# A second pair of accumulation banks for the first twelve MLP tiles, with a new written order

## Chip, cores and metric

The kernel runs on all 8 cores of one Trainium2 chip. Each core works on 4 of the 32 batches and none waits for another. The metric is the device time of the slowest core, in microseconds. Each core has TensorE (matmul), VectorE (DVE), ScalarE (ACT), GpSimd (POOL) and the queue of SyncE (SP), each with its own instruction stream; they meet by semaphores.

## What is computed

Two transformer layers on x of shape (32, 256, 128) in float32. Cut to what matters:

```python
xn = layernorm(x)
x = x + attn0(xn) + moe(xn)      # 16 heads of 8, position slopes; base MLP + top-2 of 8 experts
xn = layernorm(x)
x = x + attn1(xn) + dense(xn)    # 16 heads, position bias; dense = xn @ CB.T * SCB/127 + bias
# MLP: gu = x @ wgu; y = (silu(gu[:, :352]) * gu[:, 352:]) @ wd
# expert weights: softmax over 8, the best two, renormed
```

## The kernel before

A core's 1024 tokens are 8 token tiles of 128. An MLP tile n is 128 tokens through one MLP. Tiles 0 to 7 are the base MLP. Tiles 8 to 30 are expert tiles: tokens are sorted by expert on the device, each expert has as many tiles as its tokens need, and a tile's weights and tokens are picked by index.

The stages of an MLP tile are named in the code and below:
- `xtile` (from tile 8): TensorE transposes the gathered tokens, ScalarE copies them out of a shared bank.
- `gate`, `up` (L944): TensorE, nine matmuls of float16 halves each, into the banks `ps_gate` and `ps_up`.
- `tanh` (L609): ScalarE, on `ps_gate`.
- `gate_g` (L845): VectorE, (tanh + 1) times `ps_gate`, into `gated`. `gate_u` (L852): VectorE, `gated` times `ps_up`, into `a`.
- `down` (L954): TensorE, six matmuls, into a shared bank; `y`: VectorE (tiles 0 to 7) or ScalarE (from tile 8) takes it out.
- `w_copy` (L546) and `x_gather` (L555): GpSimd copies a tile's weights to `w_tile` and gathers its tokens.

`weights` and `w_high` split the weights of each MLP into float16 halves on ScalarE and GpSimd. `router`, `route`, `ranks`, `slots`, `experts`, `mix_weights` and `inverse` find each token's experts and places; `e2` is ScalarE's part of it. Most of this is VectorE's. `squares`, `bias` and `dense_w` prepare the square weights of a layer.

Attention of one layer and batch (l, b): `qk` and `v` project; `split_qk` splits q and k and writes them to DRAM; `strips` loads them back as strips of 32 rows; `max` (16 per batch, L981, into the two banks of `ps_max`) and `exp` (16 per batch, L981, into the two banks of `ps_exp`) are the same scores in two layouts. VectorE reduces the first to row maxima (L839), `maxT` brings these into the strips, ScalarE takes exponentials of the second (L626). `pv` (L995), `norm_ctx`, `ctxT` and `out` finish a batch. `strips` of a batch waits until the last `exp` matmul of two batches before is done. `y_gather` and `mix` add the experts' outputs.

All orders are written out. `ORDER` holds for each engine the list of its stages, as `gate.0.0.7` for kind, layer, batch and number; a program outside chose them. `TURNS` gives for each stage with a shared bank which of four banks it takes: two of its own, and `ps_gate` and `ps_up` once the last tile is through. All waits are derived from these lists. The eight PSUM banks are two of `ps_max`, two of `ps_exp`, `ps_gate`, `ps_up` and two shared.

A `gate` waits until `gate_g` of the tile before has read `ps_gate`, an `up` until `gate_u` of the tile before has read `ps_up`.

## Time and profile before

| what | us |
|---|---|
| median of 3 runs | 245.56 (244.94 to 246.23) |
| the profiled execution | 243.83 |
| its span on the slowest core (core 3) | 242.0 |
| TensorE busy | 200.9 (83%) |
| VectorE busy | 166.3 (69%) |
| ScalarE busy | 139.6 (58%) |
| GpSimd busy | 107.5 (44%) |

The profile is of one execution; its times start at the first instruction of the core. PE is matmul, PEld the load of weights. A line names the instruction's source line in the kernel before, its output and inputs, and, in brackets, how long the engine sat idle before it and what ended that.

### The profile page before, as it was taken

How to read it: one execution, taken by the hardware profiler on the slowest of the kernel's cores; microseconds unless marked ns; L12 is line 12 of the kernel's file. 1: busy time of each engine (PE TensorE's matmuls, PEld its weight loads, DVE VectorE, ACT ScalarE, POOL GpSimd, SP SyncE). 2: the span in 40 equal slices, each digit the busy share in tenths (PEclk: the TensorE clock that was granted, in tenths of full speed). 3: DMA queues.
4: the chain of work that ended last, by engine and by line, in shares of the span. 5: the costliest groups of instructions: out<-in, count | busy, mean ns of one | idle time of the engine just before them, and what ended most of it. 6: DMA issues, size and time to landing. Idle time of an engine off the chain costs nothing.

```text
span 242.0 us, 5742 instructions; the slowest of 8 cores (234.9 to 242.0 us)
## 1 busy us (share of the span) xinstructions
PE 200.9 (83%) x2106; PEld 143.9 (59%) x2106; DVE 166.3 (69%) x390; ACT 139.6 (58%) x300; POOL 107.5 (44%) x108
## 2 busy tenths in 40 slices
...
GB/s 121 284 309 312 270 127 73 23 14 170 112 81 56 47 47 44 61 126 16 44 37 11 91 15 93 114 34 88 99 48 20 93 65 64 26 24 23 3 22 22
DMA packets 26685, 20.13 MB, mean 83 GB/s; under 512 B 2609, under 2 KB 24625, under 8 KB 26658
## 3 DMA queue, kind: packets, MB, share of 16 engines
...
## 4 chain that ended last, share of the span: by engine, by line
PE 58%; DVE 17%; ACT 7%; issue 6%; DMA 4%; POOL 3%; SPq 2%; another core or an unknown queue 1%; POOLq 1%; DVEq 0%; ACTq 0%
PE shared L954 10%; PE ps_exp L981 9%; PE ps_max L981 8%; PE ps_gate L944 7%; PE ps_up L944 7%; PE ps_gate L995 5%; DVE row_max L839 5%; ACT prob L626 5%; DMA k_strips<-scratch 3%; SPq L474 2%; DVE a L852 2%; DMA x_in<-x 1%; PE shared L1020 1%; POOL w_tile L546 1%; DVE xn L754 1%
## 5 line engine op out<-in xcount | busy, mean ns | idle before, releaser
L839 DVE TENSOR_REDUCE row_max<-ps_max 128x2 f32<-128x512 f32 x128 | 81.8, 683 | 16.3 <-PE ps_max L981 15.6
L626 ACT ACTIVATE prob<-ps_exp 128x512 f32<-128x512 f32 x128 | 71.4, 597 | 10.6 <-PE ps_exp L981 9.8
L981 PE MATMUL ps_exp<-q_strips,k_strips 128*128 128x256 f16 x256 | 45.8, 274 | 4.0 <-ACT prob L626 2.5
L981 PE MATMUL ps_max<-k_strips,q_strips 128*128 128x256 f16 x256 | 45.8, 274 | 3.8 <-DMA k_strips<-scratch 2.0
L546 POOL COPY w_tile<-w_all 128x1152 uint32 x23 | 26.2, 1144 | 14.7 <-PE shared L954 9.0
L609 ACT ACTIVATE tanh<-ps_gate 128x384 f32<-128x384 f32 x31 | 15.2, 492 | 28.8 <-PE ps_gate L944 27.1
L981 PEld LDWEIGHTS ps_exp<-q_strips,k_strips 128*128 128x128 f16 x256 | 20.4, 97 | 17.3 <-ACT prob L626 10.7
L981 PEld LDWEIGHTS ps_max<-k_strips,q_strips 128*128 128x128 f16 x256 | 20.0, 97 | 16.9 <-DVE row_max L839 9.4
L555 POOL DMA_INDIRECT xt<-x_all,x_index x23 | 22.6, 981 | 10.3 <-PE shared L926 5.6
L845 DVE SCALAR_TENSOR_TENSOR gated<-tanh,ps_gate 128x384 f32<-128x384 f32 x31 | 17.0, 549 | 12.5 <-ACT tanh L609 12.5
L570 POOL DMA_INDIRECT early<-y_slots,slot_u x16 | 15.4, 960 | 21.6 <-ACT prob L626 12.1
L852 DVE SCALAR_TENSOR_TENSOR a<-gated,ps_up 128x384 f32<-128x384 f32 x31 | 17.1, 550 | 7.1 <-PE ps_up L944 3.7
L954 PE MATMUL shared<-w_tile,a 128*128 128x128 f32 x132 | 19.7, 286 | 0.9 <-DVE a L852 0.4
L995 PE MATMUL ps_gate<-prob,V 128*32 128x256 f32 x288 | 18.2, 383 | 0.0
L954 PEld LDWEIGHTS shared<-w_tile,a 128*128 128x128 f32 x132 | 16.4, 191 | 3.1 <-DVE a L852 2.2
L944 PE MATMUL ps_gate<-xt,w_tile 128*128 128x128 f16 x207 | 15.3, 219 | 1.8 <-POOL w_tile L546 1.1
L944 PE MATMUL ps_up<-xt,w_tile 128*128 128x128 f16 x207 | 15.3, 219 | 1.4 <-issue 0.9
L514 POOL TENSOR_TENSOR w_all<-prob,w_all 128x768 f16<-128x768 f32 x9 | 14.8, 1659 | 0.4 <-ACT w_all L587 0.3
L944 PEld LDWEIGHTS ps_gate<-xt,w_tile 128*128 128x128 f16 x207 | 12.5, 98 | 3.8 <-POOL w_tile L546 2.2
L616 ACT ACTIVATE y_sb<-shared 128x128 f32<-128x128 f32 x22 | 6.2, 280 | 14.0 <-PE shared L954 13.5
L944 PEld LDWEIGHTS ps_up<-xt,w_tile 128*128 128x128 f16 x207 | 12.8, 98 | 2.2 <-issue 1.3
L525 POOL TENSOR_TENSOR qk<-qk 128x512 f16<-128x512 f32 x8 | 9.2, 1158 | 10.8 <-DVE qk L878 10.8
(193 smaller groups left out, 291.7 us busy)
## 6 DMA issues: line engine op xcount, KB each, us to landing
...
```

Of the source, the lines that this page charges most:

```text
L546: nc.gpsimd.tensor_copy(w_tile[n % W_SLOTS][:, :].bitcast(u32), w_all[:, 1:MLPS, :][:, bass.ds(expert, 1), :].bitcast(u32).rearrange("p e ...
L555: pool.indirect_dma_start(xt[n % X_SLOTS][:, :], None, x_all, bass.IndirectOffsetOnAxis(x_index[:, k:k + 1], 0)).then_inc(x_gathered[n % X ...
L570: pool.indirect_dma_start(y_choice[b][:, HID * n:HID * (n + 1)], None, y_slots, bass.IndirectOffsetOnAxis(slot_u[:, column:column + 1], 0) ...
L609: nc.scalar.activation(tanh_sb[n % 2][:, :], ps_gate[:, 0:FT * 128], ACT.Tanh, scale=0.5 / GU_SCALE).then_inc(tanh_done.sem, 1)
L626: nc.scalar.activation(prob[:, u, t, j], ps_exp[:, n % 2], ACT.Exp, scale=1.0 / SIGMA).then_inc(exp_used.sem, 1)
L839: nc.vector.tensor_reduce(row_max[p][:, t, PAIRS * j + 2 * u:PAIRS * j + 2 * u + 2], ps_max[:, n % 2], axis=AX.X, op=ALU.max).then_inc(max ...
L845: nc.vector.scalar_tensor_tensor(gated[n % 2][:, :], tanh_sb[n % 2][:, :], 1.0, ps_gate[:, 0:FT * 128], op0=ALU.add, op1=ALU.mult).then_in ...
L852: nc.vector.scalar_tensor_tensor(a32[n % 2][:, :], gated[n % 2][:, :], 0.5 / GU_SCALE ** 2, ps_up[:, 0:FT * 128], op0=ALU.mult, op1=ALU.mu ...
L944: last = nc.tensor.matmul(bank[:, 128 * f:128 * f + 128], weights_of(n, w_half, (side * FT + f) * 128), moving[:, x_half, :], start=(k == ...
L954: last = nc.tensor.matmul(shared[TURN[here]][:, 0:HID], a32[n % 2][:, 128 * f:128 * f + 128], down[:, 128 * f:128 * f + 128], start=(f == ...
L981: last = nc.tensor.matmul(bank[:, n % 2, i, :], stationary, moving, start=True, stop=True)
L995: last = nc.tensor.matmul(bank[32 * c:32 * c + 32, 0:SEQ], V[p][:, pair, ODD * k:ODD * k + 32], prob[:, u, t, j, i, :], start=(t == 0 and ...
```

## The change

For tiles below 12 (`PAIRED`), odd tiles take the two banks of `ps_exp` as gate and up bank; even tiles and all from 12 on keep `ps_gate` and `ps_up`. `gate` and `up` of a tile up to 12 wait for the reader of the tile two before, from 13 on for that of the tile before. `tanh`, `gate_g` and `gate_u` read the tile's own pair. The first `exp` matmul waits until `gate_u` 11 is done.

```diff
+PAIRED = 12
+        def glu_bank(side, n):
+            if n < PAIRED and n % 2:
+                return ps_exp[:, side].rearrange("p i q -> p (i q)")
+            return ps_up if side else ps_gate
...
-                    side, bank, full = (0, ps_gate, gate_full) if kind == "gate" else (1, ps_up, up_full)
-                    if n:
+                    side, full = (0, gate_full) if kind == "gate" else (1, up_full)
+                    bank = glu_bank(side, n)
+                    held = n - 2 if n <= PAIRED else n - 1
+                    if held >= 0:
                         free, reader = (a_done, "gate_u") if side else (gated_done, "gate_g")
-                        pe.wait_ge(free.sem, free.at(reader, 0, 0, n - 1))
+                        pe.wait_ge(free.sem, free.at(reader, 0, 0, held))
...
+                        if (l, b, n) == (0, 0, 0):
+                            pe.wait_ge(a_done.sem, a_done.at("gate_u", 0, 0, PAIRED - 1))
```

All five lists in `ORDER` and the list `TURNS` are new. They hold the same stages in another order (82, 103, 287, 293 and 472 for SP, GpSimd, ScalarE, VectorE and TensorE). The core of it, TensorE from the start to tile 9, before and after:

```
xT.0.0.0 xT.0.3.0 router.0.0.0 bias.0.0.0 router.0.3.0 gate.0.0.0 up.0.0.0 xT.0.2.0 router.0.2.0 xT.0.1.0 gate.0.0.1 router.0.1.0 up.0.0.1
qk.0.1.0 gate.0.0.2 qk.0.0.0 ranks.0.0.0 gate.0.0.3 up.0.0.2 qk.0.2.0 down.0.0.0 inverse.0.0.0 up.0.0.3 gate.0.0.4 down.0.0.1 down.0.0.2
bias.1.0.0 gate.0.0.5 up.0.0.4 down.0.0.3 gate.0.0.6 up.0.0.5 down.0.0.4 up.0.0.6 gate.0.0.7 xtile.0.0.8 up.0.0.7 down.0.0.5 down.0.0.6
gate.0.0.8 up.0.0.8 xtile.0.0.9 down.0.0.7 gate.0.0.9
```

```
xT.0.0.0 xT.0.2.0 xT.0.3.0 bias.0.0.0 gate.0.0.0 router.0.2.0 gate.0.0.1 router.0.0.0 up.0.0.0 up.0.0.1 xT.0.1.0 router.0.3.0 router.0.1.0
up.0.0.2 qk.0.0.0 v.0.1.0 gate.0.0.2 up.0.0.3 v.0.0.0 qk.0.1.0 ranks.0.0.0 gate.0.0.3 gate.0.0.4 qk.0.2.0 down.0.0.0 down.0.0.1 gate.0.0.5
up.0.0.4 up.0.0.5 inverse.0.0.0 down.0.0.2 gate.0.0.6 down.0.0.3 down.0.0.4 up.0.0.6 gate.0.0.7 down.0.0.5 up.0.0.7 down.0.0.6 down.0.0.7
bias.1.0.0 xtile.0.0.8 xtile.0.0.9 gate.0.0.8 gate.0.0.9
```

VectorE after, from routing to tile 8 (before, `squares.1.0.0` stood between `gate_g.0.0.4` and `y.0.0.2`, `bias.1.0.0` and `dense_w.0.0.0` between tiles 5 and 7):

```
squares.0.0.0 route.0.0.0 gate_g.0.0.2 split_qk.0.0.0 mix_weights.0.0.0 slots.0.0.0 experts.0.0.0 gate_g.0.0.3
gate_u.0.0.2 gate_u.0.0.3 y.0.0.1 y.0.0.0 gate_g.0.0.4 inverse.0.0.0 gate_u.0.0.4 y.0.0.2 split_qk.0.1.0 y.0.0.3 gate_g.0.0.5 y.0.0.4
gate_u.0.0.5 gate_g.0.0.6 gate_u.0.0.6 y.0.0.5 gate_g.0.0.7 gate_u.0.0.7 y.0.0.6 y.0.0.7 squares.1.0.0 bias.1.0.0 dense_w.0.0.0 split_qk.0.2.0
gate_g.0.0.8
```

ScalarE after has `e2`, `qk.0.0.0`, `v.0.1.0`, `tanh.0.0.2` and `v.0.0.0` ahead of `weights.0.0.3`, and `squares.1.0.0 dense_w.0.0.0` ahead of `xtile.0.0.8`. On TensorE the first `exp` stands before `gate.0.0.23` (before: ahead of `gate.0.0.19`) and the last `exp` of that batch just ahead of `gate.0.0.28`, with 11 stages from there to `max.0.2.0`; `pv.0.1.0` stands behind `exp.0.1.15`; `out.1.0.0`, `v.1.3.0` and `norm_ctx.1.1.0` stand ahead of `max.1.3.0`; `pv.1.3.0` and `pv.1.3.1` ahead of `exp.1.3.8`.

## Rows read from the trace of the kernel before

**Rows 1.** The cores: span and mean granted TensorE clock.
```profile
core 3: 242.0 us, clock 0.967
...
die 1 (median of its cores): 235.9 us, clock 0.968
```

**Rows 2.** Stretches of core 3: busy time by engine, granted clock, DMA share, GB/s.
```profile
28.00:36.00 8.00, 3.88 (x40) 2.86 (x38) 7.59 (x21) 7.69 (x14) 7.73 (x7) 0.72 0.57 151
36.00:40.00 4.00, 2.76 (x31) 2.69 (x28) 3.51 (x10) 0.40 (x2) 2.87 (x3) 0.50 0.15 36
...
85.60:118.40 32.80, 30.39 (x366) 26.45 (x363) 22.64 (x41) 19.78 (x51) 18.82 (x18) 1.00 0.21 58
...
218.00:242.00 24.00, 17.62 (x193) 9.07 (x192) 4.48 (x10) 13.26 (x28) 0.00 (x0) 0.95 0.05 17
```

**Rows 3.** Timeline of VectorE, 20 to 42: start, duration, instruction, idle before it.
```profile
20.99 1.13 DVE L727 SCALAR_TENSOR_TENSOR wqkv<-wsq,wqkv 128x384 f16<-128x384 f32 x1
...
24.10 0.64 DVE L771 MAX8 top<-logit 128x8 f32<-128x8 f32 x8
...
28.83 0.21 DVE L790 TENSOR_TENSOR more<-shared,small 128x64 f32<-128x64 f32 x1
...
36.80 0.54 DVE L852 SCALAR_TENSOR_TENSOR a<-gated,ps_up 128x384 f32<-128x384 f32 x1
...
37.93 0.55 DVE L831 TENSOR_SCALAR den<-e 128x8 f32<-128x8 f32 x1
...
40.99 0.29 DVE L860 TENSOR_TENSOR acc<-shared,acc 128x128 f32<-128x128 f32 x1 [1.37 <-PE shared L954]
...
41.66 2.83 DVE L727 SCALAR_TENSOR_TENSOR wqkv<-wsq,wqkv 128x384 f16<-128x384 f32 x1
```

**Rows 4.** Waits of all engines, 20 to 56: total, times, longest.
```profile
PE ps_up L944 <- DVE a L852: 3.7, 4, 1.5
```

**Rows 5.** The chain that ended last, 46 to 50: start, what it adds.
```profile
46.41 1.39 PE shared L954 x6
47.79 0.94 PE ps_gate L944 x9
48.73 0.50 PE ps_up L944 x9
49.23 0.72 PE shared L954 x6
```

**Rows 6.** Timeline of TensorE, 35 to 56.
```profile
35.65 0.60 PE L1038 MATMUL shared<-tile_token,lane_hot 128*128 128x23 f16 x16 [0.49 <-ACT qk L649]
...
53.38 0.67 PE L944 MATMUL ps_gate<-xt,w_tile 128*128 128x128 f16 x9
...
55.37 0.66 PE L944 MATMUL ps_gate<-xt,w_tile 128*128 128x128 f16 x9
```

**Rows 7.** Timeline of GpSimd at 40.
```profile
40.74 3.31 POOL L546 COPY w_tile<-w_all 128x1152 uint32 x3
```

**Rows 8.** Waits of TensorE, 53 to 118.
```profile
PE ps_gate L944 <- POOL w_tile L546: 1.1, 3, 0.5
```

**Rows 9.** Timelines of the SP queue and of TensorE at the strip loads.
```profile
134.82 0.37 SPq L471 DMA_DIRECT2D q_strips<-scratch  x1
...
140.49 0.61 PE L981 MATMUL ps_max<-k_strips,q_strips 128*128 128x256 f16 x4 [0.71 <-DMA k_strips<-scratch]
...
208.34 0.61 PE L981 MATMUL ps_max<-k_strips,q_strips 128*128 128x256 f16 x4 [1.29 <-DMA k_strips<-scratch]
```

**Rows 10.** Timeline of ScalarE and TensorE in the tail.
```profile
229.32 1.09 ACT L626 ACTIVATE prob<-ps_exp 128x512 f32<-128x512 f32 x2 [0.45 <-PE ps_exp L981]
229.43 1.07 PE L995 MATMUL ps_gate<-prob,V 128*32 128x256 f32 x16
...
230.86 3.28 ACT L626 ACTIVATE prob<-ps_exp 128x512 f32<-128x512 f32 x6
```

**Rows 11.** Timeline of ScalarE at 127.
```profile
127.89 0.38 ACT L633 ACTIVATE pv_sb<-ps_gate 128x256 f32<-128x256 f32 x1 [2.20 <-remote]
```

More of the change, by code:

```diff
@@ L102 @@
[L102 to L103 removed]
+        rows.0.0.0 xT.0.0.0 weights.0.0.0 w_high.0.0.0 squares.0.0.0 xT.0.2.0 rows.0.2.0 rows.0.3.0 rows.0.1.0 xT.0.3.0 tanh.0.0.0 tanh.0.0.1
+        weights.0.0.1 w_high.0.0.1 xT.0.1.0 weights.0.0.2 w_high.0.0.2 e2.0.0.0 qk.0.0.0 v.0.1.0 tanh.0.0.2 v.0.0.0 weights.0.0.3 qk.0.1.0 w_high.0.0.3
@@ new lines @@
+        tanh.0.0.4 qk.0.2.0 weights.0.0.4 w_high.0.0.4 tanh.0.0.3 weights.0.0.5 w_high.0.0.5 weights.0.0.6 w_high.0.0.6 weights.0.0.7 w_high.0.0.7
+        weights.0.0.8 w_high.0.0.8 tanh.0.0.5 tanh.0.0.6 tanh.0.0.7 squares.1.0.0 dense_w.0.0.0 xtile.0.0.8 xtile.0.0.9 tanh.0.0.8 tanh.0.0.9
+        xtile.0.0.10 tanh.0.0.10 y.0.0.8 y.0.0.9 xtile.0.0.11 y.0.0.10 xtile.0.0.12 tanh.0.0.11 xtile.0.0.13 tanh.0.0.12 xtile.0.0.14 y.0.0.11
+        tanh.0.0.13 y.0.0.12 tanh.0.0.14 y.0.0.13 xtile.0.0.15 qk.0.3.0 tanh.0.0.15 y.0.0.14 xtile.0.0.16 tanh.0.0.16 xtile.0.0.17 y.0.0.15 xtile.0.0.18
@@ L104 @@
     """,
     "dve": """
-        pads.0.0.0 stats.0.0.0 aggr.0.0.0 norm.0.0.0 stats.0.1.0 aggr.0.1.0 xn.0.0.0 stats.0.3.0 stats.0.2.0 aggr.0.3.0 aggr.0.2.0 norm.0.1.0 xn.0.3.0
-        consts.0.0.0 router.0.0.0 xn.0.2.0 xn.0.1.0 router.0.3.0 slope_parts.0.0.0 router.0.2.0 gate_g.0.0.0 squares.0.0.0 gate_u.0.0.0 router.0.1.0
-        bias.0.0.0 gate_g.0.0.1 route.0.0.0 gate_g.0.0.2 split_qk.0.0.0 gate_u.0.0.1 slots.0.0.0 experts.0.0.0 gate_u.0.0.2 y.0.0.0 gate_g.0.0.3
-        mix_weights.0.0.0 inverse.0.0.0 split_qk.0.1.0 y.0.0.1 gate_g.0.0.4 squares.1.0.0 y.0.0.2 gate_u.0.0.3 split_qk.0.2.0 gate_g.0.0.5 gate_u.0.0.4
@@ L130 @@
-        norm_ctx.1.3.0 ctx_n.1.3.0 out.1.3.0
+        pads.0.0.0 stats.0.0.0 aggr.0.0.0 norm.0.0.0 stats.0.1.0 aggr.0.1.0 xn.0.0.0 stats.0.2.0 aggr.0.2.0 stats.0.3.0 aggr.0.3.0 norm.0.1.0 xn.0.2.0
+        xn.0.3.0 xn.0.1.0 consts.0.0.0 bias.0.0.0 slope_parts.0.0.0 router.0.0.0 router.0.2.0 gate_g.0.0.1 gate_g.0.0.0 router.0.3.0 gate_u.0.0.1
+        gate_u.0.0.0 router.0.1.0 squares.0.0.0 route.0.0.0 gate_g.0.0.2 split_qk.0.0.0 mix_weights.0.0.0 slots.0.0.0 experts.0.0.0 gate_g.0.0.3
+        gate_u.0.0.2 gate_u.0.0.3 y.0.0.1 y.0.0.0 gate_g.0.0.4 inverse.0.0.0 gate_u.0.0.4 y.0.0.2 split_qk.0.1.0 y.0.0.3 gate_g.0.0.5 y.0.0.4
@@ L131 @@
+        ctx_n.1.3.0 out.1.3.0
     """,
     "pe": """
-        xT.0.0.0 xT.0.3.0 router.0.0.0 bias.0.0.0 router.0.3.0 gate.0.0.0 up.0.0.0 xT.0.2.0 router.0.2.0 xT.0.1.0 gate.0.0.1 router.0.1.0 up.0.0.1
-        qk.0.1.0 gate.0.0.2 qk.0.0.0 ranks.0.0.0 gate.0.0.3 up.0.0.2 qk.0.2.0 down.0.0.0 inverse.0.0.0 up.0.0.3 gate.0.0.4 down.0.0.1 down.0.0.2
-        bias.1.0.0 gate.0.0.5 up.0.0.4 down.0.0.3 gate.0.0.6 up.0.0.5 down.0.0.4 up.0.0.6 gate.0.0.7 xtile.0.0.8 up.0.0.7 down.0.0.5 down.0.0.6
-        gate.0.0.8 up.0.0.8 xtile.0.0.9 down.0.0.7 gate.0.0.9 down.0.0.8 up.0.0.9 xtile.0.0.10 max.0.0.0 xtile.0.0.11 max.0.0.1 down.0.0.9 gate.0.0.10
@@ new lines @@
+        up.0.0.2 qk.0.0.0 v.0.1.0 gate.0.0.2 up.0.0.3 v.0.0.0 qk.0.1.0 ranks.0.0.0 gate.0.0.3 gate.0.0.4 qk.0.2.0 down.0.0.0 down.0.0.1 gate.0.0.5
+        up.0.0.4 up.0.0.5 inverse.0.0.0 down.0.0.2 gate.0.0.6 down.0.0.3 down.0.0.4 up.0.0.6 gate.0.0.7 down.0.0.5 up.0.0.7 down.0.0.6 down.0.0.7
+        bias.1.0.0 xtile.0.0.8 xtile.0.0.9 gate.0.0.8 gate.0.0.9 up.0.0.8 xtile.0.0.10 up.0.0.9 gate.0.0.10 down.0.0.8 up.0.0.10 down.0.0.9 max.0.0.0
+        xtile.0.0.11 down.0.0.10 xtile.0.0.12 gate.0.0.11 max.0.0.1 max.0.0.2 up.0.0.11 xtile.0.0.13 max.0.0.3 gate.0.0.12 up.0.0.12 max.0.0.4
```

178 lines of the change are left out of this document (85 added, 93 removed).

## Prediction

> **What bounds the kernel now.** I read the cores first [rows 1]: the time is set by cores 0 to 3, and the profile shown is of core 3. Its execution took 243.83 us around a span of 242.0; the median of the runs shown is 245.56, that is 1.73 more. Every term below is a difference in the span, laid on the median at the end. A change within 0.5% (1.2 us) is about what a measurement of this kernel can't tell from none.
>
> Then the stretches [rows 2]. They show TensorE busy in most of the span, but not evenly. In 85.6 to 118.4, the second half of the expert tiles, it is busy 30.39 of 32.8 us. Earlier it is different: 3.88 us of 8 in 28 to 36 and 2.76 of 4 in 36 to 40, with a granted clock of 0.72 and 0.50. VectorE is busy for 7.59 of the 8 us in 28 to 36: that is the routing arithmetic. At the end, 218 to 242, TensorE is down to 17.62 of 24. So the start is bounded by a chain through VectorE, with TensorE starved and slow behind it; the middle by TensorE's own work; the last 24 us by a chain through TensorE, ScalarE and VectorE.
>
> The timeline of VectorE [rows 3] gives the start. Routing begins at 24.10, the slots at 28.83, and the gate product after it is only at 36.80. In that time TensorE may write no new gate tile beyond the one open: its waits [rows 4] name VectorE's second product (`a`, L852) as what it waited for before `up`, 3.7 us in 4 waits. The chain of waits [rows 5] shows both paces side by side: the six matmuls of a `down` add 1.39 us at 46.41 and 0.72 at 49.23, the nine of a `gate` 0.94 at 47.79 and those of an `up` 0.50 at 48.73. That is the 1.2 GHz level against the 2.4 GHz level. For `gate` and `up` alike I count 0.96 and 0.50.
>
> **The second pair, tiles 0 to 7.** Total work hardly changes (the same 472 stages on TensorE); only what may run early does.
> - Start. Before routing VectorE now also has `gate_u` 1 and 0, but these fall into its waits for `router`. `squares` layer 0 (1.13 us [rows 3]) moves behind the last `router`, whose matmuls I place at 23.1. Routing then starts at about 24.3. `mix_weights` (three instructions from 37.93 on, 0.9) is now ahead of the slots in place of `gate_u` 1 (0.5). Slots start near 29.4 and the first product behind them near 37.4, 0.6 later than before.
> - What TensorE has done by then: `gate` 3, 4, `up` 2, 3, `down` 0, 1 and both early `v`. Before, `up` 3, `gate` 4 and `down` 1 were open at 36.8, that is 0.96 + 0.96 + 1.39 = 3.3 us at the slow pace. ScalarE's weight conversions run later, since `e2` and three other copies go ahead of them; I put their end at 39.2, GpSimd's last subtraction at 40.9 and the first gather's end at 43.3. Its tile is wanted at 49, so 5.7 us cover it.
> - From 37.9 TensorE runs at the slow pace `gate` 5, `up` 4, `up` 5, `inverse` (0.6 [rows 6]), `down` 2, `gate` 6: 4 x 0.96 + 0.6 + 1.39 = 5.8, to 43.7. With no wait of 1.5 us between (before, `squares` layer 1 held VectorE for 2.83 us at 41.66 [rows 3] and the next `up` behind it) I take the fast pace from there: five `down`, two `up`, one `gate`: 5 x 0.72 + 3 x 0.50 = 5.1. `down` 7 ends near 48.9, against 55.4 before, when `gate` 9 follows it [rows 6].
> - The border. In the new order `squares` and `bias` of layer 1 stand on VectorE behind `y` 7, and ScalarE has `dense_w` ahead of `xtile` 8. So between `down` 7 and `gate` 8 lies a chain: `y` 0.3, `squares` 1.1, `bias` 0.7, `dense_w` 0.35, `xtile` 0.4, 2.85 in all. `gate` 8 starts near 51.75 and `gate` 9 near 52.25, against 55.37. Not done yet at that point, unlike before, are `up` 8 and `xtile` 10 (0.5 + 0.1). Gain 55.37 - 52.25 - 0.6 = **2.5 us**.
> - Bounds. If TensorE stays slow until `down` 7, the second part takes 5 x 1.39 + 3 x 0.96 = 9.8 instead of 5.1, 4.7 more: a loss of 2.2. At best VectorE's waits between 36.8 and 54.67 go, eight of them with 5.2 us in all, the first and longest 1.37 [rows 3]: gain 5.2.
>
> `squares` took 2.83 us beside the three `w_tile` copies of GpSimd at 40.74 [rows 7], and 1.13 at 20.99. In the new order only `w_copy` 8 to 10 remain near, and I place them, one gather each between, before 48.9; so I take 1.1, with 2.83 as the other bound. The Trainium skill, "SBUF — State Buffer", section "Who interferes with whom", has it that a VectorE instruction with two SBUF inputs contends with a GpSimd instruction that reads SBUF; `squares` has two such inputs, and the two rows agree. By that rule one copy at the border would cost 1.7 us more.
>
> **Tiles 8 to 30.** From 12 on the old single pair holds again, and the first block of exponentials must wait until tile 11 is read. It moves from before `gate` 19 to before `gate` 23, so there is no new wait; the maxima of batch 1 take its place. In 85.6 to 118.4 ScalarE is busy 19.78 of 32.8 us [rows 2] with fifteen of the sixteen exponentials of batch 0; in the new order all sixteen (0.55 each [rows 10]) fall between `gate` 23 and 28, in half that time, so its room of 13 us over 32.8 shrinks to about 2 over 16. Nearest rows: the three waits of `gate` for `w_tile` copies, 1.1 us [rows 8], could go; the 2 us of room could be lost. I take +0.5 (bounds -1.1, +2).
>
> **Strips.** A strip load goes out when its buffers' last exponential is in, and the next maxima wait for it: from 134.82 to 140.49 for layer 0, batch 3, and up to 208.34 for layer 1, batch 3, with TensorE idle 0.71 and 1.29 [rows 9]. In the new order `pv` 1.0 stands inside the first gap (5.8 us of work instead of 4.8), and `out`, `v` and `norm_ctx` of layer 1, batches 0, 3 and 1, inside the second (0.45 + 0.34 + 0.44 = 1.2 more). Terms -0.7 and -1.2. Batch 2's load, at 101.25 with 13 us of cover, now gets 5.8 us for a need of about 6: +0.3. Bounds of the three together -2.0 and +1.
>
> **The tail.** Before, exponentials 8 and 9 of the last batch came between its first two `pv`; ScalarE had them at 229.32, and from 230.86 the next six took 3.28 us without a gap, to 234.14 [rows 10]. Now both `pv` come first, and exponential 8 reaches ScalarE near 230.4 with eight of 0.55 to go: 234.8. Term +0.7 (bounds 0, +1). The wait of 2.2 us at ScalarE ahead of 127.89 [rows 11] has no releaser that an order moves; I leave it, bound -2.2.
>
> **Sum.** -2.5 + 0.5 - 0.7 - 1.2 + 0.3 + 0.7 = -2.9 us: 240.9 for an execution like the profiled one, and 242.7 us on the median.
>
> **Rivals.**
> - The border stalls (slower). For it: the chain crosses engines five times, TensorE has only `bias` and two transposes meanwhile, and gaps of 1 to 2 us stand ahead of the slow groups in 28 to 48. Against: it is shorter than the routing gap. If `squares` meets a copy the chain is 1.7 longer, and TensorE, after such a gap, takes `gate` 8 to 10 and `up` 8 to 10 at the slow pace as it did behind the routing gap (6 x 0.46 = 2.8): +4.5, 247.2 us. It decides from 4.1 on (2.9 + 1.2). Chance 0.20.
> - The banks give nothing (same). For it: `gate` and `up` wait for products, and VectorE, at 7.59 of 8, makes them; a second bank doesn't make it faster. Against: from 36.8 to 54.67 it waits 5.2 us. Then the first term is 0: 245.2 us. Chance 0.20. The Trainium skill, "TensorE: Matmul & The Clock Gate", section "HAM oscillation — how this bites in real kernels", reports a kernel in which PSUM double-buffering brought no further gain once TensorE was kept at work; by that the change would end here. In this trace TensorE is not kept at work before 53.4, which speaks against it.
> - The fast pace holds from 37.9 and VectorE's waits all go: first term -5.2 for -2.5, 240.0 us. For it: tiles 5 to 7 no longer alternate with one bank pair. Against: the routing gap itself stays. Chance 0.18.
> - The forecast: 0.42, its own range 241.2 to 244.3.
>
> Range 239.8 to 246.9. Faster: 0.18 and nearly all of 0.42, less a little: 0.57. Same: 0.16 of the second rival, 0.03 of the forecast, 0.02 of the first: 0.21. Slower 0.22.
>
> **What the profile of the changed kernel would show.** First product behind the slots at 37 to 38; `down` 7's end at 48 to 50 (if past 53, the pace stayed low and the first term is wrong); `gate` 9 near 52; `squares` layer 1 near 1.1 (if 2.8, the first rival); no wait ahead of the maxima of layer 1, batch 3, and below 0.5 ahead of layer 0, batch 2; in the last batch, ScalarE idle about 1 us ahead of exponential 8. Wrong would make it: a lower pace after the border, or a gain at `gate` 9 that is gone by tile 30.

## The result, and the profile after

The changed kernel is slower. In the first measurement it took 250.31 us (median of 4 runs, 248.54 to 250.95) against 245.25 for the kernel before beside it: a ratio of 1.0184 (95% interval 1.0106 to 1.0263). In a second measurement, with more runs, it was 247.75 against 245.40, a ratio of 1.0127 (1.0081 to 1.0173). The forecast was 242.7 us and its range ended at 246.9; both medians lie above it. Medians of times are over all executions of a kernel, while ratios, their intervals and the die medians quoted for a kernel's repeated executions leave out those in which the chip's second, slower state disturbed a die.

To read the cores one must know that the median core of one die ends behind that of the other in the executions of every kernel, mostly by 5 to 9 us; which die it is varies. So stages are compared below within the quicker and within the slower die.

The cores of the profiled execution (248.54 us; span 246.7 on core 5):

```profile
core 2: 236.5 us, clock 0.969
...
core 5: 246.7 us, clock 0.954
...
die 0 (median of its cores): 236.1 us, clock 0.973
die 1 (median of its cores): 243.5 us, clock 0.965
```

In [rows 1] the slower die had core 3 at 242.0, and the quicker one a median of 235.9. The quicker die has gained nothing, and the slower one lost.

Core 5 by stretches, columns as in [rows 2]:

```profile
28.00:36.00 8.00, 4.11 (x56) 3.47 (x54) 7.55 (x23) 7.90 (x15) 6.84 (x5) 1.00 0.60 150
36.00:40.00 4.00, 2.57 (x25) 2.60 (x26) 3.13 (x9) 3.94 (x6) 4.00 (x4) 0.57 0.21 53
...
44.00:48.00 4.00, 3.82 (x47) 3.57 (x45) 2.52 (x7) 0.00 (x0) 3.45 (x4) 1.00 0.54 100
48.00:53.40 5.40, 3.07 (x13) 2.85 (x14) 2.48 (x8) 0.90 (x2) 1.81 (x2) 0.70 0.05 12
53.40:66.00 12.60, 11.49 (x115) 10.49 (x115) 6.09 (x13) 5.02 (x14) 7.83 (x8) 0.72 0.17 48
```

The clock is back at 1.00 in 44 to 48, as forecast, and falls a second time: 0.70 in 48 to 53.4, where TensorE is busy 3.07 of 5.4 us, and 0.72 in the 12.6 us behind. TensorE's timeline of that core shows what stands there:

```profile
50.33 1.65 PE L964 MATMUL shared<-w_all,a 128*128 128x128 f32 x6 [2.51 <-DVE a L860]
51.77 0.63 PE L1019 MATMUL shared<-wsq,small 128*128 128x128 f32 x2
52.34 1.22 PE L1021 MATMUL shared<-row_one,ones_one 1*128 1x128 f32 x4
53.35 0.63 PE L1023 MATMUL shared<-row_one,ones_one 1*128 1x128 f32 x2
54.65 0.59 PE L934 MATMUL shared<-half_consts,xt 128*128 128x128 f16 x4 [0.67 <-DVE brow L732]
55.55 1.12 PE L954 MATMUL ps_gate<-xt,w_tile 128*128 128x128 f16 x9 [0.31 <-issue]
56.46 1.17 PE L954 MATMUL ps_exp<-xt,w_tile 128*128 128x128 f16 x9
```

The first row is `down` 7, the next three are `bias` of layer 1, then `xtile` 8 and 9, `gate` 8 and `gate` 9. `bias`, 2.2 us at this clock, stands between `down` 7 and everything that follows, and what follows waits for VectorE's copy of it. On this core the clock had fallen already when `down` 7 began (1.65 us, against 0.94 on core 2): TensorE had waited 2.51 us for VectorE ahead of it, in a standstill whose rows the last section has, so here the chain did not bring the clock down (it is at 0.50 from 50.2 on) but runs at the low one. On core 2, of the quicker die, the same rows are:

```profile
49.21 0.94 PE L964 MATMUL shared<-w_all,a 128*128 128x128 f32 x6 [0.34 <-DVE a L860]
49.98 0.39 PE L1019 MATMUL shared<-wsq,small 128*128 128x128 f32 x2
...
52.00 0.40 PE L934 MATMUL shared<-half_consts,xt 128*128 128x128 f16 x4 [0.78 <-DVE brow L732]
52.80 0.66 PE L954 MATMUL ps_gate<-xt,w_tile 128*128 128x128 f16 x9 [0.39 <-issue]
53.30 0.67 PE L954 MATMUL ps_exp<-xt,w_tile 128*128 128x128 f16 x9
```

There `gate` 8 starts 2.65 us after `down` 7's end at 50.15; on core 5 it is 3.6 (51.98 to 55.55). So the chain is as long as it was priced (2.85) where the clock holds, and the clock does not hold on five of the eight cores (on all eight in the repeat): their records show half clock between 49 and 60 for 3.4 to 10.2 us. `squares`, forecast at 1.1, took 0.55 on core 5:

```profile
52.22 0.55 DVE L735 SCALAR_TENSOR_TENSOR wqkv<-wsq,wqkv 128x384 f16<-128x384 f32 x1
```

But it took 2.28 on core 1 and 0.84 to 1.02 on four more, and in the repeat 1.66 to 2.22 on five of eight cores. On all ten it ends 0.42 or 0.43 us behind a copy of GpSimd.

The strips, and what took their place. In the page's list of groups, the weight loads of the maxima of the kernel before and then after (busy, mean ns, idle before them, what ended most of it):

```profile
L981 PEld LDWEIGHTS ps_max<-k_strips,q_strips 128*128 128x128 f16 x256 | 20.0, 97 | 16.9 <-DVE row_max L839 9.4
```

```profile
L994 PEld LDWEIGHTS ps_max<-k_strips,q_strips 128*128 128x128 f16 x256 | 19.1, 98 | 18.7 <-DVE row_max L847 15.5
```

and TensorE where the strips of layer 1, batch 3, are first used, which answers to the last line of [rows 9]:

```profile
212.67 0.60 PE L994 MATMUL ps_max<-k_strips,q_strips 128*128 128x256 f16 x4
...
213.90 0.28 PE L994 MATMUL ps_max<-k_strips,q_strips 128*128 128x256 f16 x1 [0.64 <-DVE row_max L847]
```

The waits of TensorE for strips are gone, both of them. Instead its weight loads wait longer for VectorE's `row_max`, 15.5 us in all and not 9.4; their whole idle time went from 16.9 to 18.7.

The tail on ScalarE, which answers to [rows 10]:

```profile
234.23 0.38 ACT L641 ACTIVATE pv_sb<-shared 128x256 f32<-128x256 f32 x1 [1.02 <-PE shared L1008]
234.52 4.36 ACT L634 ACTIVATE prob<-ps_exp 128x512 f32<-128x512 f32 x8
```

ScalarE idles 1.02 us ahead of exponential 8, and then has eight exponentials to go without a gap.

**Where the time went.** From VectorE's and ScalarE's instructions, which the trace has complete, I took seven stages of every profiled kernel, as medians over the four cores of the quicker and of the slower die. The marks are the ends of the second products of tiles 7 and 9 (VectorE), of the copies of the second `pv` of layer 0, batch 1, and of layer 1, batch 0 (ScalarE), and of exponentials 7 and 15 of the last batch (ScalarE). Times in us:

| kernel | die | to tile 7 | to tile 9 | to L0 b1 | to L1 b0 | to exp 7 | to exp 15 | to the end | span |
|---|---|---|---|---|---|---|---|---|---|
| before | quicker | 54.1 | 4.4 | 75.6 | 51.7 | 36.3 | 5.5 | 7.9 | 235.9 |
| before | slower | 53.3 | 4.4 | 80.7 | 52.9 | 35.8 | 5.5 | 7.9 | 240.8 |
| changed, first | quicker | 48.4 | 7.0 | 75.0 | 53.1 | 37.8 | 5.9 | 8.2 | 236.1 |
| changed, first | slower | 50.0 | 8.8 | 81.1 | 52.5 | 37.8 | 5.9 | 7.9 | 243.5 |
| changed, repeat | quicker | 47.5 | 9.2 | 75.3 | 53.3 | 37.8 | 5.9 | 8.0 | 236.5 |
| changed, repeat | slower | 48.9 | 9.1 | 80.6 | 53.0 | 37.8 | 5.9 | 8.2 | 243.4 |

The new order reaches tile 7 some 3.3 to 6.6 us earlier, gives 2.6 to 4.8 back between tiles 7 and 9 (part of it is work of tile 8 that the kernel before has done by then), and loses 1.5 to 2 more in layer 1 and 0.4 in the tail.

### The profile page after: what moved, and what is told of

It is laid out like the page before. It is cut to its first block, busy times and chain, and to the rows that moved or that the text cites. A ratio compares the mean times of both kernels' runs of the same rounds, so it can differ in the third digit from the quotient of the medians.

```text
span 246.7 us, 5743 instructions; the slowest of 8 cores (234.9 to 246.7 us)
## 1 busy us (share of the span) xinstructions
PE 206.7 (84%) x2106; PEld 148.1 (60%) x2106; DVE 164.8 (67%) x390; ACT 140.7 (57%) x300; POOL 107.6 (44%) x108
## 4 chain that ended last, share of the span: by engine, by line
PE 63%; DVE 14%; ACT 6%; issue 5%; POOL 4%; another core or an unknown queue 3%; DMA 2%; POOLq 1%; SPq 0%; DVEq 0%
PE ps_max L994 12%; PE ps_exp L994 9%; PE shared L964 6%; PE ps_gate L954 5%; PE ps_up L954 4%; DVE row_max L847 4%; PE shared L1008 4%; PE ps_gate L1008 4%; ACT prob L634 3%; PE ps_up L1008 3%; PE ps_exp L954 3%; POOL w_tile L554 2%; DMA x_in<-x 2%; PE shared L934 2%
## 5 line engine op out<-in xcount | busy, mean ns | idle before, releaser
L634 ACT ACTIVATE prob<-ps_exp 128x512 f32<-128x512 f32 x128 | 72.3, 598 | 10.3 <-PE ps_exp L994 7.2
L994 PE MATMUL ps_max<-k_strips,q_strips 128*128 128x256 f16 x256 | 47.9, 277 | 2.7 <-DVE row_max L847 2.1
L994 PEld LDWEIGHTS ps_max<-k_strips,q_strips 128*128 128x128 f16 x256 | 19.1, 98 | 18.7 <-DVE row_max L847 15.5
L994 PEld LDWEIGHTS ps_exp<-q_strips,k_strips 128*128 128x128 f16 x256 | 21.5, 98 | 14.3 <-ACT prob L634 7.9
L853 DVE SCALAR_TENSOR_TENSOR gated<-tanh,ps_gate 128x384 f32<-128x384 f32 x25 | 13.8, 551 | 11.0 <-ACT tanh L617 9.8
L617 ACT ACTIVATE tanh<-ps_gate 128x384 f32<-128x384 f32 x25 | 12.3, 490 | 15.4 <-PE ps_gate L954 14.6
L860 DVE SCALAR_TENSOR_TENSOR a<-gated,ps_up 128x384 f32<-128x384 f32 x25 | 13.8, 550 | 4.7 <-PE shared L964 1.6
L954 PE MATMUL ps_up<-xt,w_tile 128*128 128x128 f16 x189 | 14.5, 223 | 1.2 <-DVE a L860 1.1
L954 PEld LDWEIGHTS ps_up<-xt,w_tile 128*128 128x128 f16 x189 | 12.2, 100 | 2.2 <-POOL w_tile L554 1.3
L1028 PE MATMUL shared<-small,xn 128*128 128x128 f32 x8 | 2.5, 431 | 12.0 <-DVE xn L762 12.0
```

The lines of the kernel that those rows point to most:

```text
L634: nc.scalar.activation(prob[:, u, t, j], ps_exp[:, n % 2], ACT.Exp, scale=1.0 / SIGMA).then_inc(exp_used.sem, 1)
L853: nc.vector.scalar_tensor_tensor(gated[n % 2][:, :], tanh_sb[n % 2][:, :], 1.0, glu_bank(0, n)[:, 0:FT * 128], op0=ALU.add, op1=ALU.mult). ...
L860: nc.vector.scalar_tensor_tensor(a32[n % 2][:, :], gated[n % 2][:, :], 0.5 / GU_SCALE ** 2, glu_bank(1, n)[:, 0:FT * 128], op0=ALU.mult, o ...
L954: last = nc.tensor.matmul(bank[:, 128 * f:128 * f + 128], weights_of(n, w_half, (side * FT + f) * 128), moving[:, x_half, :], start=(k == ...
L994: last = nc.tensor.matmul(bank[:, n % 2, i, :], stationary, moving, start=True, stop=True)
```

## The experiments

Each was timed beside the kernel before (medians of it from 244.64 to 245.40 us), and cuts through the orders were made where both orders have the same stages behind them on each engine. All but one are written on the changed kernel's code, so they have the second pair.

### The changed kernel again

No edit.

> The changed kernel once more, unchanged, beside the kernel before. Theory 1, the loss belongs to the new program and to one die only: 249 to 251 us, with the four cores of one die at 234 to 238 and those of the other at 241 to 249, and stalls of 1.5 to 2.4 us that both ScalarE and VectorE show at once on the slower die. Theory 2, it was chance of that chip or launch: 244 to 247 us and no such stalls.

Measured: 247.75 us, ratio 1.0127 (1.0081 to 1.0173). The loss comes back, with the other die as the slower one; the time lies between the two theories. The long stalls of theory 1 come back too, and on the slower die alone. In 46 to 50 us VectorE stands still for 1.5 to 1.8 us on three cores of that die in each of the two profiles, and for 0.8 on the fourth in the first; the profile names no instruction that ended it (`<-remote`). More follow, of 0.9 to 2.4 us, near 90, 130 and 172. On the quicker die there is none of them. They are not the whole of the loss: in the executions of this launch the quicker die, which has none, ends at 236.6 against 234.6 with the kernel before, 2.0 us later, and the slower at 243.1 against 241.5. What they cost the slower die no run isolates.

### The banks alone

The order and the turns of the kernel before, on the code of the changed one:

```diff
 ORDER, TURNS: as before
+PAIRED = 12
+held = n - 2 if n <= PAIRED else n - 1
+if n < PAIRED and n % 2: return ps_exp[:, side]...
```

> The order of before, with the second pair of banks for the first twelve tiles and nothing else changed. Theory 1, an order that was laid out for one pair can use little of the second (the waits of gate and up for products were 3.7 us in 4 waits, most of them behind the routing, where VectorE's own order sets the time): -0.3 to -1.5 us against before, 244 to 245. Theory 2, the banks themselves cost something (two tiles' products now meet the exponentials' banks): +1 us or more. Theory 3, the banks are the whole gain of the start (2.5 us at gate 9): 243 or less.

> The order of before with the second pair for twelve tiles once more, for an interval. Theory 1, the banks alone are worth 2 to 3.3 us (the earlier look gave 242.07 against 245.40; the second window of half clock, at 44 to 51 with the kernel before, is gone on most cores): 242 to 243.2. Theory 2, it was a good draw of the clock: 244.5 or more.

Measured: 242.07 us beside 245.40 (4 runs), and in five rounds 242.51 beside 244.64, ratio 0.9929 (0.9862 to 0.9997). The first of these has four executions, from 239.63 to 244.00. The banks with the old order gain 1.7 us by that ratio and 2.1 to 3.3 by the medians; that alone beats both kernels. Core 1 of the first of the two profiles, by stretches:

```profile
40.00:44.00 4.00, 4.00 (x44) 3.75 (x44) 3.40 (x10) 0.83 (x2) 3.62 (x3) 0.99 0.54 82
44.00:48.00 4.00, 4.00 (x60) 3.97 (x58) 3.18 (x12) 0.81 (x2) 3.07 (x4) 1.00 0.09 23
```

TensorE has no gap in 40 to 48 and runs at full clock. Core 4 of the kernel before, in the same place:

```profile
40.00:44.00 4.00, 3.33 (x26) 2.92 (x25) 3.42 (x3) 0.59 (x2) 3.82 (x5) 0.84 0.33 84
44.00:48.00 4.00, 3.11 (x23) 3.08 (x24) 2.74 (x11) 0.00 (x0) 1.87 (x2) 0.59 0.11 33
```

Gaps, and a second drop to half clock at 44 to 51, which seven of its eight cores have. The timelines of VectorE and GpSimd show what divides the cores that gained from those that did not. Core 6 of the banks-alone kernel, one of two that did not gain, and core 0, which did (for each core VectorE's `squares` of layer 1, then GpSimd's three copies):

```profile
41.78 3.77 DVE L730 SCALAR_TENSOR_TENSOR wqkv<-wsq,wqkv 128x384 f16<-128x384 f32 x1
...
41.82 3.31 POOL L549 COPY w_tile<-w_all 128x1152 uint32 x3
```

```profile
41.11 0.55 DVE L730 SCALAR_TENSOR_TENSOR wqkv<-wsq,wqkv 128x384 f16<-128x384 f32 x1
...
41.46 3.59 POOL L549 COPY w_tile<-w_all 128x1152 uint32 x3
```

In the eight profiles of kernels with the second pair and the old start (64 cores), `squares` starts before the first copy on all. Where it is at least 0.31 us ahead it takes 0.55 us (29 cores); where it is 0.30 us ahead or less it takes 3.76 to 4.03 and ends 0.42 us behind the third copy, on every one (35 cores). Tile 7's mark is at 47.4 to 51.0 on the first and 51.1 to 54.0 on the second; the second drop of the clock is on none of the first and on 19 of the second.

A short `squares` does not yet mean that VectorE is through without a stall. On 14 of those 29 cores another instruction meets the copies, the cast of `split_qk` three stages later, with 2.59 to 3.04 us against 0.42 quiet. Tile 7's mark has a median of 49.3 us where neither is held up (15 cores), 50.5 where the cast is (14) and 52.4 where `squares` is (35).

In the kernel before all eight collide (2.82 to 4.03), as the row of 2.83 in [rows 3] with that of [rows 7] already said. There it starts from 0.91 us behind the first copy to 0.30 ahead of it; with the second pair it starts earlier against the copies, and on 6, 4 and 5 of 8 cores in the three profiles of the banks alone it is far enough ahead.

### `squares` behind the copies, and among them

Three kernels change where `squares` meets the copies; a fourth is the banks alone again. In each of the three one word of VectorE's order moves:

```diff
-dve: gate_g.0.0.4 squares.1.0.0 y.0.0.2 gate_u.0.0.3 split_qk.0.2.0 gate_g.0.0.5 gate_u.0.0.4 y.0.0.3
+dve: gate_g.0.0.4 y.0.0.2 gate_u.0.0.3 split_qk.0.2.0 gate_g.0.0.5 gate_u.0.0.4 y.0.0.3 squares.1.0.0
 "inside" instead: gate_g.0.0.4 y.0.0.2 squares.1.0.0 gate_u.0.0.3
```

> The kernel before, one pair of banks, with one edit: squares of layer 1 on VectorE stands behind y 3 instead of ahead of y 2, that is past GpSimd's three copies. Theory 1, the collision is the whole: squares takes 0.5 to 1.1 us, the second product of tile 7 ends at 50 to 51.5 in place of 53 to 54, the second window of half clock is rarer, and the kernel is 2 to 3 us faster than before, 242 to 243. Theory 2, the banks are what gains: squares short, but tile 7 still past 52.5, and the time within 1 us of before.

> The same edit with the second pair for twelve tiles. Theory 1 (collision alone counts): as the one-pair kernel with the edit, 242 to 243, and 0.5 to 1 us better than the banks alone, since no core collides. Theory 2 (both count and add up): 241 or less, tile 7 at 49 or earlier.

> The second pair for twelve tiles, with squares one stage later, behind y 2, so that it starts while GpSimd's copies run. Theory 1 (collision): squares takes 2 to 3.5 us on every core, tile 7 ends past 51.5, and the gain of the banks is mostly gone: 243.8 to 245. Theory 2 (banks): 242 to 243.

> The banks alone on the order of before, a third time, as the kernel the other three are read against: 242 to 243, with squares at 0.55 us on 4 to 7 of 8 cores.

| kernel | median us | ratio (95% interval) | `squares`, us | second drop of the clock | to tile 7, quicker and slower die |
|---|---|---|---|---|---|
| one pair, `squares` late | 242.89 | 0.9904 (0.9870 to 0.9939) | 0.54 or 0.55 on all | 0 of 8 | 52.0, 52.6 |
| banks, `squares` late | 241.85 | 0.9868 (0.9818 to 0.9917) | 0.54 on all | 0 of 8 | 50.9, 51.6 |
| banks, `squares` inside | 243.12 | 0.9941 (0.9905 to 0.9978) | 3.19 to 3.90 on all | 4 of 8 | 52.3, 53.1 |
| banks alone | 242.54 | 0.9902 (0.9867 to 0.9937) | 0.55 on 5, 3.91 to 4.00 on 3 | 3 of 8 | 50.8, 50.4 |

VectorE and GpSimd of core 5 with banks and `squares` late:

```profile
43.24 2.60 DVE L881 CAST qk<-qk 128x512 f16<-128x512 f32 x1
...
46.89 0.54 DVE L730 SCALAR_TENSOR_TENSOR wqkv<-wsq,wqkv 128x384 f16<-128x384 f32 x1
...
42.24 3.31 POOL L549 COPY w_tile<-w_all 128x1152 uint32 x3
```

The kernel before with that one word moved, and no second pair, gains 1.0%, 2.4 us: as much as the banks alone. The banks with `squares` held up on all cores gain 0.6%, 1.4 us. Both edits together gain 1.3%, 3.2 us, the lowest median of the study and faster than both kernels that were compared; the interval overlaps that of the banks alone. So each theory had half of it, and the details missed: with one pair tile 7's mark is at 52.0 and 52.6 and not at 50 to 51.5, and with `squares` inside 243.12 us is less than the 243.8 of theory 1.

The first row of the last fence shows that the late kernels do not get rid of the stall: with `squares` out of the way the cast of `split_qk` meets the copies. It takes 2.60 to 3.31 us on all eight cores with the banks, and 2.78 to 3.23 on seven of eight with one pair (1.65 on the other), against 0.42 to 0.50 in the kernel before and with `squares` inside. What changed is what stands behind the stall. With `squares` held up, `gate_u` 3 is behind it and ends 4.4 us (before) and 4.2 us (inside) after the start of the first copy, in the median of the cores. With the cast held up it is ahead of it and ends after 0.8 us (one pair) and 0.7 (banks), and `gate_u` 4 after 4.5 instead of 6.3 and 5.5. That the gain comes from these two products is what the rows suggest; no run moves them apart from `squares`. To have `squares` ahead of `gate_u` 3 when the copies come costs 1.8 us with the banks (0.9941 against 0.9868) and 2.4 without; what the stall itself costs no run shows, as none is without one on all cores. The banks are worth 1.4 us where `squares` is held up everywhere, and 0.9 where it is late; the intervals of that last pair overlap.

### Front new, back new

> New order and banks up to the second product of the probabilities of layer 0, batch 1 (the start, all 31 tiles and two batches of layer 0), the order of before from the projection's transposes of layer 1, batch 0, on. Theory 1, the loss on the slower die comes from the order of the first 130 us: 247 to 250 us. Theory 2, it comes from the later batches and the tail: 242 to 244 us, the gain of the start kept. The quicker die should end 1 to 2 us earlier than with the kernel before by either.

> The complement: order of before up to the projection's transposes of layer 1, batch 0, the new order from there to the end (with it the gap for the strips of layer 0, batch 3, and layer 1, batch 3, and the tail). Theory 1 (loss in the first 130 us): 245 to 247 us, that is +0 to +1.5 for the tail. Theory 2 (loss in the later batches and the tail): 248 to 251 us.

Both have the second pair, so they are measured against the banks alone (die medians of the launch: quicker 231.4, slower 237.7, of two executions). The new front gives 234.2 and 241.2, also of two, that is 2.7 and 3.5 more (its median time, 248.46 of 4 runs from 244.46 to 253.32, is too scattered to lean on; the quicker die does not end the expected 1 to 2 us ahead of the kernel before, at 234.6). The new back gives 235.5 and 241.6, 4.1 and 3.9 more, with 245.41 us, ratio 0.9976 (0.9929 to 1.0022). Some of the latter is `squares` held up, on four of its eight cores against two. So both halves of the new order cost, and what the banks gain pays for about one of the two. The single theories, that all the loss lies in one half, both fell.

### The border undone, and the border alone

In the changed kernel, the preparation of layer 1's weights goes back among tiles 3 to 6:

```diff
 dve:  y.0.0.3 + squares.1.0.0 ... gate_u.0.0.5 + bias.1.0.0 ... gate_u.0.0.6 + dense_w.0.0.0
-dve:  y.0.0.7 squares.1.0.0 bias.1.0.0 dense_w.0.0.0 split_qk.0.2.0
+dve:  y.0.0.7 split_qk.0.2.0
 pe:   down.0.0.4 + bias.1.0.0
 act:  squares.1.0.0 ahead of tanh.0.0.5, dense_w.0.0.0 ahead of tanh.0.0.7
```

> The changed kernel with the preparation of layer 1's weights (squares, bias, dense_w of layer 1 on VectorE, ScalarE and TensorE) taken out from between tile 7 and tile 8 and put among tiles 3 to 6, as the kernel before has it; all else as changed. Theory 1, the chain at the border leaves TensorE idle and costs the fast clock behind it: the window of half clock at 50 to 58 goes, the second product of tile 9 ends 2 to 4 us earlier (52 to 54 after a start at 0, where the routing index is out at 37), and the kernel is 2 to 4 us faster than the changed one, about 244 to 246. Theory 2, the loss of the first 130 us lies in the order of tiles 8 to 30: less than 1 us faster than the changed one, and the gain at tile 9 is gone by tile 30.

Measured: 245.15 us, ratio to before 1.0029 (0.9990 to 1.0068); the changed kernel's was 1.0127. That is 2.4 us less. The quicker die, which has no standstills in either kernel, is at 233.5 in its executions, 3.1 us less than with the changed kernel; the slower is at 241.0, 2.0 less. Core 5's stretches are at full clock, where the changed kernel had 0.70 and 0.72:

```profile
48.00:53.40 5.40, 2.79 (x29) 2.24 (x26) 3.54 (x8) 0.92 (x3) 2.52 (x3) 1.00 0.05 12
53.40:66.00 12.60, 11.57 (x149) 10.46 (x147) 8.35 (x16) 6.21 (x16) 9.58 (x10) 1.00 0.37 92
```

No core has half clock between 44 and 130. From tile 7 to tile 9 it is 5.0 and 5.4 us instead of 7.0 to 9.2; tile 7 itself comes 0.5 to 2.6 us later (50.1, 50.5), since the preparation is now in front of it. Theory 1 held for the time, while tile 9 ends at 55.1 and 55.9 and not at 52 to 54. TensorE is idle in 48 to 53.4 here too (busy 2.79 of 5.4), and the clock did not fall.

The other way round, that part of the new order alone on the order of before:

```diff
 pe:   down.0.0.7 + bias.1.0.0 xtile.0.0.8 xtile.0.0.9 gate.0.0.8 up.0.0.8
 dve:  y.0.0.7 + squares.1.0.0 bias.1.0.0 dense_w.0.0.0 gate_g.0.0.8 gate_u.0.0.8
 act:  tanh.0.0.7 + squares.1.0.0 dense_w.0.0.0
```

> The same kernel (order of before, banks for twelve tiles) with one part of the new order alone: the preparation of layer 1's weights stands between tile 7 and tile 8 on TensorE, VectorE and ScalarE, and tile 8 behind it. Theory 1, the chain at the border (idle TensorE, then the slow clock on tiles 8 to 10): second product of tile 9 ends 4 to 8 us behind that of tile 7 plus the work moved, in place of 4.4, a window of half clock at 50 to 57, and 2 to 4 us over the kernel without it. Theory 2, the border costs nothing where tiles 3 to 7 run freely because of it: within 0.7 us.

Measured: 248.54 us, ratio 1.0200 (1.0138 to 1.0262), against 0.9929 for the banks alone beside it: 6.6 us for this one part by the ratios, 6.0 by the medians, where theory 1 had 2 to 4, although `squares` takes 0.55 on all its cores. From tile 7 to tile 9 it is 11.1 and 10.5 us instead of 4.4. Part of that is the work of tile 8 that is now behind tile 7. TensorE of core 7, from `down` 7 on:

```profile
52.66 0.94 PE L959 MATMUL shared<-w_all,a 128*128 128x128 f32 x6 [0.15 <-DVE a L855]
53.98 0.49 PE L1014 MATMUL shared<-wsq,small 128*128 128x128 f32 x2 [0.38 <-DVE acc L863]
...
56.62 0.27 PE L929 MATMUL shared<-half_consts,xt 128*128 128x128 f16 x2 [1.07 <-ACT xt L609]
56.74 0.66 PE L949 MATMUL ps_gate<-xt,w_tile 128*128 128x128 f16 x9
...
60.42 0.94 PE L959 MATMUL shared<-w_tile,a 128*128 128x128 f32 x6 [1.45 <-issue]
```

Half clock between 53 and 65 is there on five of eight cores, and not on this one, which sets the time. What it has is another instruction held up, on VectorE ahead of tile 8's products:

```profile
56.23 2.98 DVE L734 SCALAR_TENSOR_TENSOR w_dense<-small,w_dense 128x128 f16<-128x128 f32 x1 [0.38 <-ACT w_dense L596]
59.14 0.54 DVE L848 SCALAR_TENSOR_TENSOR gated<-tanh,ps_gate 128x384 f32<-128x384 f32 x1
```

This is `dense_w`, 2.98 or 2.99 us on all eight cores, beside a gather and `split_qk`'s subtractions on GpSimd (55.82 to 59.05 on this core). It takes 0.28 or 0.29 on every core of the kernel before and of the changed kernel. `tanh` 8 was through at 57.93, so `gate_g` 8 waited some 1.2 us more for it. So the 6.0 us are not a price of the border in the changed kernel: its chain is in them, and the clock on five cores, but also a hold-up that the changed kernel does not have. Besides, four of these cores have half clock at 46 to 52 although `squares` is not held up; on all eight the cast of `split_qk` is, with 2.60 to 3.31 us.

### The new front with the border mended

The two edits above together: the new order up to layer 0, batch 1, its border as in the first of them; the order of before behind.

> The new order of the start and the expert tiles, but with the preparation of layer 1's weights among tiles 3 to 6, and the order of before from layer 1, batch 0, on; banks for twelve tiles. Theory 1, once the border is mended the new start is worth no more than the banks alone: within 1 us of them, 242 to 243.5. Theory 2, what the new order starts early (tile 7's second product 2 us earlier) is kept: 240 to 241.

Measured: 244.19 us (7 runs), ratio 1.0031 (0.9965 to 1.0098), above both theories and 1.7 us over the banks alone in that launch (242.51, ratio 0.9929; the intervals overlap). Its die medians are 231.4 and 239.8, those of the banks alone 232.1 and 239.0: 0.7 less on the quicker die, 0.8 more on the slower. Theory 2 fell: no gain of the new front is left beyond what the banks give. Whether it still costs something these runs can't tell.

### Tail, middle, and a lump

> Banks for the first twelve tiles, the order of before up to the last step of the products of layer 1, batch 0, and the new order from there to the end (the maxima of batch 2 on, so both late batches and the tail). Measured against the same banks with the order of before alone (242.07, 3.3 us faster than before). Theory 1, the tail costs 1.7 us by the end minus the last maximum (22.4 before, 24.0 to 24.2 in the new order): 243.5 to 244.2. Theory 2, the back's 3.3 us come from the middle batches: 242 to 242.5.

> Banks for the first twelve tiles and the order of before, but the new order between the projection's transposes of layer 1, batch 0, and the products of layer 1, batch 0 (the third strips of layer 0 lie at its beginning). Theory 1 (tail 1.7, middle 1.6 of the back's 3.3): 243.2 to 244. Theory 2 (the strips' gap shrinks by 0.7 as forecast): 241 to 242.

Measured: tail 246.66 us, ratio 1.0054 (1.0005 to 1.0103); middle 245.45, ratio 1.0016 (0.9967 to 1.0066), both above both theories. Part of the excess can be `squares`, held up for 3.8 to 4.0 us on seven of the tail's eight cores and on five of the middle's, with the same start as the banks alone; how much was not measured. So I take the parts from the stages instead:

| from L1 b0 to exp 7, quicker and slower die | us |
|---|---|
| before | 36.3, 35.8 |
| banks alone (three profiles) | 36.3, 35.6; 35.7, 35.5; 35.5, 35.7 |
| middle new | 37.1, 37.4 |
| tail new; back new; changed (two profiles) | 37.8 in all |
| lump | 37.0, 37.0 |

The two late batches of the new order cost 1.5 to 2.3 us ahead of exponential 7, and the last exponentials 0.4 (5.9 instead of 5.5).

For the lump, `v`, `norm_ctx`, `dense` and `ctxT` stand ahead of the maxima instead of among them:

```diff
-pe: qk.1.3.0 exp.1.1.0 max.1.2.0 max.1.2.1 dense.1.3.0 ... v.1.2.0 ... norm_ctx.1.0.0 ...
+pe: v.1.2.0 norm_ctx.1.0.0 qk.1.3.0 dense.1.3.0 max.1.2.0 exp.1.1.0 ctxT.1.0.0 max.1.2.1 ...
```

> The same kernel with another part of the new order alone: in layer 1 the values, the transposes of the context and the residual (v 1.2, norm_ctx 1.0, dense 1.3, ctxT 1.0, v 1.3, norm_ctx 1.1) stand in a lump ahead of the maxima of batches 2 and 3 in place of between them. Theory 1, these small stages filled TensorE's waits for VectorE's maxima, and in a lump they hold up VectorE's chain of maxima, which then sets the pace: from the copy of the second product of layer 1, batch 0, to exponential 7 of the last batch 36.5 to 38 us in place of 35.9, and 0.5 to 2 us over the kernel without it. Theory 2, the lump covers the load of the last strips (2.5 us of waits in the order of before) and gains: 35 us or less there, 0.5 to 1.2 us under the kernel without it.

Measured: 243.88 us, ratio 0.9987 (0.9922 to 1.0053), 1.4 over the banks alone, with `squares` held up on six of its cores against four; the stage, which that does not touch, takes 37.0 us, 0.7 to 1.5 more. So the lump costs what theory 1 said, but not shown is why: TensorE's weight loads wait for `row_max` no longer than without it,

```profile
PEld ps_max L989 <- DVE row_max L842: 5.5, 20, 0.9
```

against 6.7 us in 24 waits for the banks alone in the same stretch, and 9.9 in 33 for the changed kernel. The waits for `row_max` in the changed kernel come from something else in its late batches that I did not isolate.

### More tiles on the second pair

`PAIRED = 18` with the order of before.

> The order of before, with the second pair for the first 18 tiles in place of 12 (the first block of exponentials waits for the product of tile 17 then). Theory 1, what the second pair gains is the start's clock (no second window of half clock at 44 to 51) and ends there: within 0.5 us of the same order with twelve tiles, 242. Theory 2, every tile gains from it: 1 us faster than that, 241 or less.

Measured: 245.10 us of 4 runs from 241.28 to 254.11, too scattered; its dies are at 232.7 and 239.6, those for twelve tiles at 231.4 to 232.1 and 237.7 to 239.0. No further gain shows.

## Why the prediction was wrong

- **The banks.** That they gain is right, and "the banks give nothing" (0.20) fell: 0.9 to 1.4 us by themselves, 1.7 to 3.3 with what they do to `squares`. The forecast never priced them against the old order; it would have found that the old order with them is faster than the new one.
- **Routing and the first product.** Forecast 37.4; on core 5 it starts at 36.75, and `gate` 5, which waited for it, at 37.43. `down` 7's end, forecast 48.9: 50.15 on core 2, 51.98 on core 5. The fast pace came at 44.63 on core 5, forecast 43.7. `gate` 9, forecast 52.25, starts at 53.30 on core 2 and 56.46 on core 5.
- **Start term, -2.5: the first step that failed.** At the second product of tile 9 the quicker die is 2.6 us earlier than before in the first profile and 1.8 in the repeat, but the slower one, which sets the time, is 0.9 later and level (58.6 and 57.7 against 57.7). The bare chain had its length, 2.65 us at full clock against 2.85. What failed is "I take 1.1" for `squares` and the fast pace for `gate` 8 to 10 behind the chain. This is the first rival, "the border stalls", to which I gave 0.20, in both its parts: `squares` meets copies on five cores in each profile (0.84 to 2.28 us in the first, 1.66 to 2.22 in the repeat), and the clock falls on five and on eight, though on core 5 of the first before the chain begins. Its price of 4.5 compares with the 2.4 us that undoing the border gave; the 6.0 of the border alone in the old order have the hold-up of `dense_w` in them. Besides, `bias` on TensorE, 1.3 us at full clock and 2.2 at half, is on the chain; the forecast named it as what TensorE has to do meanwhile. And the slower die has the standstills of 1.5 to 1.8 us ahead of `down` 7 on three of its cores, which the quicker one has not and the forecast neither.
- **The same term from the other side.** [Rows 3] and [rows 7] have the 2.83 us of `squares` ending 0.44 behind the three copies, and the text said so. But it took as the quiet case the 1.13 us of layer 0, where the quiet duration is 0.55, so that 2.3 us are lost and not 1.7. And it took them as a risk of the new order, and as something that the new order takes out of the start, and did not ask what the old order would gain if `squares` stood elsewhere. One word moved gives 2.4 us, though not by ending the stall: the cast of `split_qk` has it then, behind `y` 2 and `gate_u` 3.
- **Tiles 8 to 30, +0.5.** From tile 9 to the end of layer 0, batch 1: -0.6 and -0.3 on the quicker die, +0.4 and -0.1 on the slower. About nothing.
- **Strips, -1.6 together: the second step that failed, with the wrong sign.** The waits for strips went, as said. But from layer 0, batch 1, to exponential 7 of the last batch the changed kernel takes 90.9 and 91.1 us on the quicker die and 90.3 and 90.8 on the slower, against 88.0 and 88.7 before: +1.6 to +3.1. The waits of 0.71 and 1.29 us [rows 9] were priced as path and their going as gain; the stages that fill them were taken from among the maxima, where they had filled other gaps. The lump shows one such move and its 0.7 to 1.5 us, though not by which wait; the rest of the stretch stays open.
- **Tail, +0.7.** From exponential 7 to 15 it is +0.4 in all five profiles with the new tail, with 1.02 us of idle ahead of exponential 8, forecast about 1.
- **ScalarE's wait of 2.2 us [rows 11]**, left in the sum. In all thirteen profiles with the old order of that stretch, ScalarE waits 2.0 to 2.4 us there on each of the four cores of the slower die and on none of the quicker; no run isolates it.

In sum for the slower die, as measured: +0.5 (start, mean of 0.9 and 0), +0.1 (tiles), +1.9 (strips' stretch, mean of 1.6 and 2.1), +0.4 (tail), 2.9 us; its median span went from 240.8 to 243.5 and 243.4. The slowest core's time, which also has the spread within the die, rose by 3.1 us (ratio 1.0127) and 4.5 (1.0184).

The Trainium skill, "SBUF — State Buffer", section "Who interferes with whom", has it, for VectorE's two-port modes, that whoever issues first gets the pair of ports shared with GpSimd for the whole instruction and the other fully blocks. The runs agree in part: `squares` takes 0.55 us where it is far enough ahead, and where it comes behind the first copy it lasts to the end of the third, without getting in between. But a start 0.03 to 0.30 us ahead in the records did not help it; it had to be 0.31.
